# Order of TensorE's work in one step of the token-tile pipeline: the turn of an h tile first, the turn of the rows after gate and up

## The chip, the cores and the metric

The kernel runs on one core of one Trainium2 chip. The metric is the device time of one execution in microseconds (us), the median of several runs.

## What is computed

The input is x, 2048 tokens of 256 values. A first feed-forward net with a low-rank part for each batch row gives c. Then comes a layer of experts on c, and a second feed-forward net with a Fourier part ends the work. The change touches the experts' layer alone, cut here to what it computes:

```python
def bitlinear(x, w):
    xn = rmsnorm(x, BIT_EPS)
    return activation_quant(xn) @ weight_quant(w).T

def bit_mlp(x, gate_proj_w, down_proj_w):
    gate, y = jnp.split(bitlinear(x, gate_proj_w), 2, axis=-1)
    return bitlinear(jax.nn.silu(gate) * y, down_proj_w)

shared_out = bit_mlp(x_flat, shared_gate_w, shared_down_w)
...
for e in range(E):                       # 8 experts, 2 for each token, capacity 320
    routed = routed + w_keep[:, None] * bit_mlp(x_flat, expert_gate_w[e], expert_down_w[e])
return routed + shared_out
```

The hidden rows h = silu(gate) * y (512 values a token) are quantized by a scale of their own row before the down product.

## The kernel before

The program has three stages on one core. The first net and the router end at about 190 us of the span. The experts' layer is a pipeline over 36 tiles of 128 rows, from 190 to 325 us. The second net with the Fourier part takes the rest; it starts with a gather from what the pipeline stored.

Of the 36 tiles (MT), numbers 0 to 15 are the tokens for the shared expert, and 16 to 35 are gathered rows for the 8 experts, 5 tiles for each pair of experts. The middle tile of each five (18, 23, 28, 33) holds rows of two experts, so its gate and up take 8 matmuls in place of 4, and its down product 8 in place of 4.

Every engine has its own program, written out by hand, and executes it in order. The engines meet in semaphores only. The pipeline is a loop over steps i from 0 to 43 on each of them, and in a step an engine works on tiles of different age: tile i, i-1 (FLIP), i-5 (CUT), i-6 (TURN), i-7 (DOWN) and i-8 (OUT). What they do for a tile g:

- PE `q_turn` (line 660): two transposes of the quantized rows into bank 7. They wait until ScalarE has emptied that bank (q_tc).
- ACT `q_copy` (969): copies the turned rows from bank 7 to q_t.
- PE `gate_up` (668): 4 matmuls of 512 columns into two banks. It waits for q_copy of its tile.
- ACT `silu` (960, work at line 967) writes g_sb; DVE `gate_times` (1325) writes the hidden row hf (line 1328) and its greatest value (line 1330); ACT `square` (991, line 994) writes the sum of squares.
- POOL `chain` (1642): for two tiles at a time, seven small operations that make the row's scale. Line 1664 writes the scale that DVE needs.
- DVE `rounded` (1332, line 1334): scales hf and adds the rounding constant (hq1).
- PE `h_turn` (681, line 687): four fp32 transposes of hf into bank 4 or 6. It waits for `rounded`.
- ACT `h_copy` (980, line 989; lines 986 and 987 for a tile of two experts): bank 4 or 6 to h_t.
- PE `down3` (690, line 696): 4 matmuls of 256 columns into bank 5. It waits for h_copy of its tile (h_tc) and, as there is one bank, for `result` of the tile before (y_ok).
- DVE `result` (1336, line 1343 for shared tiles, 1346 for experts): scales bank 5 and adds it to xs, or puts it into ys, which SyncE stores.

ScalarE's order in a step is `silu(i-1)`, `q_copy(i)`, `h_copy(i-6)`, `square(i-1)` (line 997). VectorE's is `result(i-8)`, `rounded(i-5)`, `gate_times(i-1)` (line 1349). In steps 3, 5, ..., 13 a cast of 1.03 us on ScalarE (line 957) and a subtraction of 1.23 us on VectorE (line 1322) are added for the later stage, and in steps 15, 17 and 19 two operations on VectorE (`w_clip`). A step is called long below if it has such an addition.

Of the kernel before, what the change touches and what calls it, by code (L numbers as in the profile page):

```python
# [79 lines left out]
def _program(nc, a, ctx):  # L80
# [206 lines left out]
    FLIP, CUT, TURN, DOWN, OUT = 1, 5, 6, 7, 8  # L287
# [10 lines left out]
    def late(i, lag):  # L298

        return i - lag if 0 <= i - lag < MT else None  # L300
# [172 lines left out]
    def _(pe):  # L473
# [226 lines left out]
        pe.wait_ge(q.w_out, WC)  # L700
        pe.wait_ge(q.built2, 4)
        for i in range(MT + OUT):
            for lag, work in ((0, q_turn), (FLIP, gate_up), (DOWN, down3), (TURN, h_turn)):
                if late(i, lag) is not None:
                    work(late(i, lag))

# [1055 lines left out]
```

## Time and profile before

| | us |
|---|---|
| median of 3 runs (667.13 to 670.63) | 669.1 |
| the profiled execution's own time | 668.88 |
| its span | 667.1 |
| first q_turn to last result, about | 134 |
| PE busy, share of the span | 84% |
| DVE, ACT, POOL busy | 58%, 43%, 28% |
| mean granted clock of TensorE | 0.915 |

The span is the profiled program's from its first to its last instruction; the run's own time is 1.8 us longer. Shares of busy time are means over three stages with different limits, so they say little on the pipeline; the stretch from 190 to 325 us is to be read by itself. A granted clock of 1.00 is 2.4 GHz, and 0.50 is 1.2 GHz. In the profile "idle before <- releaser" names what ended an engine's idle time.

### The profile page before, as it was taken

The page shows a single profiled execution, that of the slowest core. Times are in us where ns is not written, and L with a number is a line of the kernel's source. Part 1 is how long each engine was busy: PE and PEld are TensorE (multiplying, and loading weights), DVE is VectorE, ACT ScalarE, POOL GpSimd, SP SyncE. Part 2 cuts the span into 40 slices and gives each one's busy share as a digit, 9 for nine tenths or more (in the row PEclk, how much of TensorE's full clock was granted, in tenths as well). Part 3 has the DMA queues.
Part 4 walks back from the last instruction along what each step waited for, and adds up shares of the span by engine and source line. Part 5 has one row for each costly group of instructions (what it writes and reads, how often), then busy time and mean ns, then how long its engine had stood idle before and what let it go on. Part 6 is the DMA issues. An engine that isn't in the chain of part 4 may idle for free.

```text
span 667.1 us, 9892 instructions
## 1 busy us (share of the span) xinstructions
PE 560.7 (84%) x3253; PEld 465.7 (70%) x3262; DVE 389.0 (58%) x653; ACT 286.5 (43%) x588; POOL 186.8 (28%) x303
## 2 busy tenths in 40 slices
PE   0699999996746666887359999999999999999993
PEld 0598989895612343454248899878998899878983
DVE  2547878776857767886354552484346553383314
ACT  2355656656137655885223423452244422342210
POOL 2254646504136445664261014000230010000000
PEclk9999999997856978998759999899999999799986
DMA  6633444354602310111443302230232120230000
GB/s 197 209 119 103 146 139 139 91 144 142 203 23 75 99 49 9 36 56 57 139 154 109 127 1 64 78 113 27 77 88 93 63 94 0 64 126 2 32 1 31
DMA packets 31356, 58.68 MB, mean 88 GB/s; under 512 B 7890, under 2 KB 19252, under 8 KB 31188
## 3 DMA queue, kind: packets, MB, share of 16 engines
q1 hardware_dynamic: 26916, 50.50, 23.4%
q0 software_dynamic: 2176, 5.52, 3.3%
q10 hardware_dynamic: 2224, 2.16, 1.0%
q8 instruction: 21, 0.34, 0.2%
q14 instruction: 19, 0.16, 0.1%
HBM read 52.39 MB, written 5.78 MB: 87 GB/s over the span
## 4 chain that ended last, share of the span: by engine, by line
PE 69%; DVE 11%; issue 7%; ACT 6%; POOL 3%; SPq 1%; DMA 1%; DVEq 0%; ACTq 0%; POOLq 0%
PE bank L754 21%; PE bank L728 14%; PE bank L571 8%; PE bank L735 7%; PE bank L546 4%; PE bank L677 3%; PE bank L696 2%; PE bank L781 2%; PE bank L764 2%; ACT g_sb L967 2%; DVE hf L1328 2%; PE bank L687 2%; ACT m_junk L994 1%; DVE wq L1103 1%; PE bank L483 1%
## 5 line engine op out<-in xcount | busy, mean ns | idle before, releaser
L1444 DVE SCALAR_TENSOR_TENSOR ring_lo<-bank,ring_hi 128x512 fp32r<-128x512 f32 x96 | 66.1, 691 | 133.6 <-ACT ring_hi L1049 133.5
L1049 ACT ACTIVATE ring_hi<-bank 128x512 fp32r<-128x512 f32 x96 | 57.2, 598 | 170.6 <-PE bank L728 102.0
L728 PE MATMUL bank<-x_hi,sw 128*128 128x512 f32 x256 | 93.5, 412 | 1.4 <-DVE x_lo L1374 1.4
L754 PE MATMUL bank<-ring_hi,sw 128*128 128x512 f32 x256 | 92.1, 400 | 0.3 <-issue 0.3
L728 PEld LDWEIGHTS bank<-x_hi,sw 128*128 128x128 f32 x256 | 50.4, 197 | 13.5 <-DVE x_lo L1374 1.8
L754 PEld LDWEIGHTS bank<-ring_hi,sw 128*128 128x128 f32 x256 | 49.2, 192 | 13.6 <-issue 2.4
L1694 POOL TENSOR_TENSOR xs<-gat,bias_b 128x1024 f32<-128x1024 f32 (+1 forms) x4 | 9.6, 2392 | 159.5 <-DVE gat L1369 159.5
L728 PE MATMUL bank<-x_lo,sw 128*128 128x512 f32 x128 | 52.3, 409 | 0.0
L754 PE MATMUL bank<-ring_lo,sw 128*128 128x512 f32 x128 | 51.4, 402 | 0.0
L1438 DVE TENSOR_TENSOR tw_lo<-raw,tw_hi 128x1024 fp32r<-128x1024 f32 x32 | 39.1, 1223 | 5.9 <-ACT tw_hi L1043 5.6
L1328 DVE SCALAR_TENSOR_TENSOR hf<-bank,mst,g_sb 128x512 f32<-128x512 f32 x36 | 27.0, 750 | 23.6 <-ACT g_sb L967 23.6
L571 PE MATMUL bank<-w_hi,h_hi 128*128 128x288 f32 x128 | 38.6, 302 | 0.0
L571 PE MATMUL bank<-w_hi,h_lo 128*128 128x288 f32 x128 | 37.8, 295 | 0.0
L571 PE MATMUL bank<-w_lo,h_hi 128*128 128x288 f32 x128 | 37.6, 294 | 0.0
L735 PE MATMUL bank<-x_hi,tw_hi 128*128 128x256 f32 x128 | 36.2, 283 | 0.0
L754 PE MATMUL bank<-ring_hi,tw_lo 128*128 128x256 f32 x128 | 36.2, 283 | 0.0
L754 PE MATMUL bank<-ring_lo,tw_hi 128*128 128x256 f32 x128 | 36.2, 283 | 0.0
L754 PE MATMUL bank<-ring_hi,tw_hi 128*128 128x256 f32 x128 | 36.1, 282 | 0.0
L735 PE MATMUL bank<-x_lo,tw_hi 128*128 128x256 f32 x128 | 36.1, 282 | 0.0
L735 PE MATMUL bank<-x_hi,tw_lo 128*128 128x256 f32 x128 | 35.8, 279 | 0.0
L989 ACT ACTIVATE h_t<-bank,consts 128x512 bf16<-128x512 f32 x32 | 22.0, 688 | 31.0 <-PE bank L687 30.9
L1689 POOL DMA_INDIRECT gat<-y_d,gidx x32 | 31.9, 996 | 10.9 <-issue 8.5
(257 smaller groups left out, 1453.5 us busy)
## 6 DMA issues: line engine op xcount, KB each, us to landing
raw<-in_wi SPq DMA_DIRECT2D x16, 512.0 KB, 3.2
raw<-in_wo SPq DMA_DIRECT2D x16, 512.0 KB, 3.5
w_raw<-in_gT SPq DMA_DIRECT2D x10, 512.0 KB, 4.1
w_odd<-in_gT SPq DMA_DIRECT2D x8, 512.0 KB, 4.3
raw<-in_sw SPq DMA_DIRECT2D x8, 512.0 KB, 3.4
w_raw<-in_dT SPq DMA_DIRECT2D x5, 512.0 KB, 3.2
y_d<-ys SPq DMA_DIRECT2D x20, 128.0 KB, 1.7
x_raw<-in_xT SPq DMA_DIRECT2D x4, 512.0 KB, 6.2
```

The source lines that it names most:

```text
L546: mm(bank[UB[f]][:, :], w[:, k, fs], x[:, k, :], start=n == 0, stop=False, skip_group_check=True)
L571: last = mm(bank[OB[j]][:, 0:UP], h[:, f, j * P:(j + 1) * P], w[:, f, c0:c0 + UP], start=f == 0 and n == 0, stop=False, skip_group_check=True)
L677: last = mm(bank[out_bank][:, :], lhs, w[:, k * 2 * I + c0:k * 2 * I + c0 + I], start=n == 0, stop=n == len(seq) - 1)
L728: last = mm(out[:, :], w[:, k, fs], x[:, k, :], start=m == 0, stop=m == len(seq) - 1)
L735: last = mm(out[:, b * S:(b + 1) * S], w[:, k, fs], x[:, k, b * S:(b + 1) * S], start=b == 0 and m == 0, stop=m == len(seq) - 1, skip_grou ...
L754: last = mm(bank[AC[m]][:, cs], w[:, f, ms], x[:, cs], start=f == 0 and t == 0 and b != 1, stop=f == KF - 1 and t == 2, skip_group_check=True)
L989: fn(h_t[:, g % 2, :, :].rearrange("p k c -> p (k c)"), src, ACT.Identity, bias=NRND).then_inc(q.h_tc, 1)
L1049: fn(ring[st % 3][0][:, :], bank[HB[st % 3]][:, :], ACT.Relu).then_inc(q.h4h, 1)
L1328: stt(hf[:, g % HS, :], bank[YB[g % 2]][:, :], mst[:, 2, g:g + 1], g_sb[:, :], ALU.mult, ALU.mult).then_inc(q.hmul, 1)
L1438: tt(lo, raw[c % 2][:, :], hi.bitcast(F32), ALU.subtract).then_inc(q.tsp, 1)
L1444: stt(lo[:, :], bank[HB[st % 3]][:, :], 0.0, hi[:, :].bitcast(F32), ALU.max, ALU.subtract).then_inc(q.h4l, 1)
L1689: g.indirect_dma_start(gat[:, n, :], None, y_d, bass.IndirectOffsetOnAxis(ap=gidx[:, n:n + 1], axis=0)).then_inc(gath[n // 2], 16)
```

## The change

In every step of the pipeline PE does its four pieces of work in another order. Nothing is added and nothing removed, and no other engine's program is touched.

```diff
@@ -700,7 +700,7 @@
         for i in range(MT + OUT):
-            for lag, work in ((0, q_turn), (FLIP, gate_up), (DOWN, down3), (TURN, h_turn)):
+            for lag, work in ((TURN, h_turn), (FLIP, gate_up), (0, q_turn), (DOWN, down3)):
                 if late(i, lag) is not None:
                     work(late(i, lag))
```

PE in steps 30 and 31 (tile 23, a tile of two experts, has its down product in step 30). The names are bank, operands (id_f and id_b are the identities), with the program's buffer numbers. Before:

```order
L696 MATMUL bank5<-wq_68,h_tb_152 128x256 x4
L687 MATMUL bank4<-id_f_54,hf_149 128x128 x4
L665 MATMUL bank7<-id_b_55,xg_142 128x128 x2
L677 MATMUL bank0<-wq_68,q_t_145 128x512 x2
L677 MATMUL bank1<-wq_68,q_t_145 128x512 x2
L696 MATMUL bank5<-wq_68,h_t_150 128x256 x4
L687 MATMUL bank6<-id_f_54,hf_149 128x128 x4
```

And in the changed kernel:

```order
L696 MATMUL bank5<-wq_68,h_tb_152 128x256 x4
L687 MATMUL bank6<-id_f_54,hf_149 128x128 x4
L677 MATMUL bank0<-wq_68,q_t_145 128x512 x2
L677 MATMUL bank1<-wq_68,q_t_145 128x512 x2
L665 MATMUL bank7<-id_b_55,xg_142 128x128 x2
L696 MATMUL bank5<-wq_68,h_t_150 128x256 x4
L687 MATMUL bank4<-id_f_54,hf_149 128x128 x4
```

Two things moved. Behind the down product of tile 23 stood the turn of tile 24 (bank 4); now it is that of tile 25 (bank 6), a tile sooner. And the turn of the rows (L665) went from ahead of gate and up (L677) to behind them.

PE in the last steps of the pipeline, where only down products (bank 5) and turns (banks 4 and 6) are left. Before:

```order
L696 MATMUL bank5<-wq_68,h_ta_151 128x256 x4
L696 MATMUL bank5<-wq_68,h_tb_152 128x256 x4
L687 MATMUL bank4<-id_f_54,hf_149 128x128 x4
L696 MATMUL bank5<-wq_68,h_t_150 128x256 x4
L687 MATMUL bank6<-id_f_54,hf_149 128x128 x4
L696 MATMUL bank5<-wq_68,h_t_150 128x256 x4
```

And in the changed kernel:

```order
L687 MATMUL bank4<-id_f_54,hf_149 128x128 x4
L696 MATMUL bank5<-wq_68,h_ta_151 128x256 x4
L696 MATMUL bank5<-wq_68,h_tb_152 128x256 x4
L687 MATMUL bank6<-id_f_54,hf_149 128x128 x4
L696 MATMUL bank5<-wq_68,h_t_150 128x256 x8
```

Before, every down product stood right behind the turn of the tile that it multiplies; now the down product of the tile before lies between the two, and the last two stand together behind the last turn.

## Rows read from the trace of the kernel before

**Rows 1.** Stretches: start:end, length, busy of PE, PEld, DVE, ACT, POOL, granted clock.

```profile
191.00:208.90 17.90, 12.21 (x36) 4.11 (x38) 8.72 (x12) 11.46 (x24) 12.73 (x22) 0.50 0.20 55
208.90:309.00 100.10, 73.76 (x443) 44.28 (x449) 77.88 (x132) 70.47 (x164) 54.66 (x122) 0.91 0.17 53
```

**Rows 2.** Timeline, 283 to 290 us: start, length, engine, line, what [idle before].

```profile
283.16 0.47 DVE L1346 TENSOR_SCALAR ys<-bank,mst 128x256 f32<-128x256 f32 x1
283.55 0.48 DVE L1334 TENSOR_SCALAR hf<-hf,mst 128x512 f32<-128x512 f32 x1
...
283.78 0.60 PE L696 MATMUL bank<-wq,h_t 128*128 128x256 bf16 x4 [0.58 <-DVE ys L1346]
...
284.21 0.60 PE L687 MATMUL bank<-id_f,hf 128*128 128x128 f32 x4
...
284.65 0.28 PE L665 MATMUL bank<-id_b,xg 128*128 128x128 bf16 x2
...
284.85 0.69 ACT L989 ACTIVATE h_t<-bank,consts 128x512 bf16<-128x512 f32 x1 [0.67 <-PE bank L687]
...
286.05 0.68 ACT L967 ACTIVATE g_sb<-bank,mst 128x512 f32<-128x512 f32 x1
...
286.76 0.75 DVE L1328 SCALAR_TENSOR_TENSOR hf<-bank,mst,g_sb 128x512 f32<-128x512 f32 x1 [0.54 <-ACT g_sb L967]
...
287.22 0.59 PE L677 MATMUL bank<-wq,q_ta 128*128 128x512 bf16 x2
...
287.55 0.69 DVE L1330 TENSOR_REDUCE mst<-hf 128x1 f32<-128x512 f32 x1
...
288.09 0.59 PE L677 MATMUL bank<-wq,q_ta 128*128 128x512 bf16 x2
...
288.15 0.47 DVE L1346 TENSOR_SCALAR ys<-bank,mst 128x256 f32<-128x256 f32 x1
...
289.15 0.69 ACT L967 ACTIVATE g_sb<-bank,mst 128x512 f32<-128x512 f32 x1 [0.82 <-PE bank L677]
```

**Rows 3.** Costliest groups: h_copy (L989), with the idle time before it.

```profile
L989 ACT ACTIVATE h_t<-bank,consts 128x512 bf16<-128x512 f32 x32 | 22.0, 688 | 31.0 <-PE bank L687 30.9
```

**Rows 4.** Timeline, a step of the start: turn of rows, gate and up.

```profile
197.55 0.39 PE L665 MATMUL bank<-id_b,q_all 128*128 128x128 bf16 x2 [1.04 <-ACT q_t L978]
...
197.74 1.91 PE L677 MATMUL bank<-wq_s,q_t 128*128 128x512 bf16 x4
```

**Rows 5.** Timeline, the last steps of the pipeline.

```profile
310.22 0.47 DVE L1346 TENSOR_SCALAR ys<-bank,mst 128x256 f32<-128x256 f32 x1
...
313.12 1.03 PE L696 MATMUL bank<-wq,h_t 128*128 128x256 bf16 x4 [0.78 <-ACT h_t L989]
...
313.35 0.20 POOL L1664 TENSOR_TENSOR mst<-mst 128x2 f32<-128x2 f32 x1
...
314.19 0.48 DVE L1346 TENSOR_SCALAR ys<-bank,mst 128x256 f32<-128x256 f32 x1 [1.79 <-PE bank L696]
...
323.95 0.61 PE L696 MATMUL bank<-wq,h_t 128*128 128x256 bf16 x4 [0.78 <-ACT h_t L989]
...
324.60 0.48 DVE L1346 TENSOR_SCALAR ys<-bank,mst 128x256 f32<-128x256 f32 x1 [1.34 <-PE bank L696]
```

**Rows 6.** Timeline: casts of three long steps, two steps apart.

```profile
221.68 1.03 ACT L957 CAST sw<-raw 128x1024 fp32r<-128x1024 f32 x1
...
228.94 1.03 ACT L957 CAST sw<-raw 128x1024 fp32r<-128x1024 f32 x1
...
237.57 1.03 ACT L957 CAST sw<-raw 128x1024 fp32r<-128x1024 f32 x1
```

**Rows 7.** Timeline: first and last of seven long waits of PE.

```profile
217.24 0.60 PE L696 MATMUL bank<-wq_s,h_t 128*128 128x256 bf16 x4 [2.84 <-DVE xs L1343]
...
265.26 0.60 PE L696 MATMUL bank<-wq_s,h_t 128*128 128x256 bf16 x4 [2.61 <-DVE xs L1343]
```

**Rows 8.** Groups by line: `rounded`, busy, mean, idle before it.

```profile
L1334 DVE TENSOR_SCALAR hf<-hf,mst 128x512 f32<-128x512 f32 x36 | 17.2, 479 | 0.0
```

## The prediction

> **What bounds the kernel now.** I read first the stretches of the pipeline, then the timeline of two steps in its even part, then the group of h_copy. In 208.9 to 309 us no engine is full: in 100.1 us PE is busy 73.8, VectorE 77.9, ScalarE 70.5 and POOL 54.7, and the granted clock is mostly full, 0.91 [rows 1]. So a ring of waits sets the pace. The timeline shows it: `result` on VectorE starts at 283.16; PE has waited 0.58 us for it and starts the down product at 283.78, then the turn of the next h tile at 284.21; ScalarE has waited 0.67 us for that turn and starts h_copy at 284.85; behind h_copy, in ScalarE's fixed order, come the square and at 286.05 silu, for which VectorE has waited 0.54 us; gate_times starts at 286.76, the greatest value at 287.55, and the next-but-one `result` at 288.15 [rows 2]. The ring takes 288.15 - 283.16 = 4.99 us for two steps. h_copy waited so 19 times, 30.9 us in all [rows 3]; 4 of those are in the last steps, behind 309 us, so 15 lie in the body, one in each pair of steps.
>
> **The change, part by part.** It adds and removes no instruction and no DMA; PE's waits are those of before, in another order, and no other queue is passed. Three things follow.
>
> *1. The body.* PE's round is the same ring of four pieces, but behind a down product there now stands the turn of a tile one younger, and gate and up follow it at once. h_copy no longer needs the turn that is behind the down product of its own step: its turn was done a step ago, so the edge from PE to h_copy leaves the ring. What is late next is gate and up, which stand behind the same down product: `result` to down product 0.62 (283.16 to 283.78), down product to turn 0.43 (to 284.21), turn to gate and up 0.44 (the 284.65 at which the turn of rows stood) [rows 2]. The turn now needs `rounded` of the same step of VectorE: that starts at 283.55 and takes 0.48, so it ends at 284.03; with the 0.15 us from the end of `result` (283.63) to the down product this gives 284.18, beside the 284.21 at which the turn starts anyway. So close, I take 0.04 for it. Gate and up to silu: the one row where silu waits for them at full clock is a tile of two experts, 287.22 to 289.15, 1.93 us; its first four matmuls take 288.09 - 287.22 = 0.87, and a usual tile has four less, so 1.06. Then as now: silu to gate_times 0.71, to the greatest value 0.79, to `result` 0.60. The sum is 0.62 + 0.43 + 0.04 + 0.44 + 1.06 + 0.71 + 0.79 + 0.60 = 4.69 us for two steps, 0.30 less. In long steps the same edge is cut from the same part of the ring. In pairs at half clock gate and up end last already, and what goes is the turn of rows ahead of them, 0.19 us [rows 4]. With 15 pairs at 0.29: **4.3 us**. The bounds are 2.2 (half of the pairs gain nothing) and 5.
>
> Other engines cover it barely, not by much: VectorE's four pieces in a step take 0.39 (283.16 to 283.55), some 0.41, 0.79 and 0.60, thus 2.2 us against the 2.35 of the new pace [rows 2]. The moved turn of rows costs nothing: q_copy stands behind silu, and silu takes 0.69 after gate and up while the turn of rows takes 0.28 [rows 2]. Were that cover gone, a step would cost at most these 0.28 us.
>
> *2. The start.* Up to step 6 there is no turn and no down product. A step goes from gate and up to silu to q_copy to the turn of rows and to gate and up again. q_copy is still in it, the turn of rows (197.55 to 197.74, 0.19 us) is not [rows 4]. Some four steps are bound so; in the others the cast on ScalarE covers it: **0.8 us**, between 0 and 1.2.
>
> *3. The last steps*, when there is no gate and up. Before, each step is down product, turn, h_copy, down product. From `result` of tile 29 at 310.22 to that of tile 35 at 324.60 it takes 14.38 us [rows 5]. Now the turn and h_copy of a tile are done beside the down product and `result` of the tile before, and the ring is `result` to down product to `result`: 0.62 + 0.65 (323.95 to 324.60) = 1.27 us at full clock, 0.62 + 1.07 (313.12 to 314.19) = 1.69 at half [rows 2, 5]. Six such rounds and 0.43 (at half clock 0.83) for tile 33, which has eight matmuls, give 8.05 or 10.97 us. POOL's last scales (L1664, done at 313.55) come 3.33 us after `result` 29 [rows 5]; VectorE wants them for `rounded` of tile 34, between the third `result` (2.54) and the fourth (3.81), so they are just in time. The saving is 6.3 at full and 3.4 at half clock. Before, four of these steps ran at half clock and two at full, and I take the same: 4 x 1.69 + 2 x 1.27 + 0.83 = 10.13, a saving of **4.3 us**.
>
> The sum is 4.3 + 0.8 + 4.3 = 9.4 us. What comes behind the pipeline starts from the last `result` and its store, so all of it reaches the end. From the profiled execution's 668.9 that gives **659.5 us**; the median of the runs shown is 669.1, so the same reference. A measurement of this kernel can tell about 0.5% (3.3 us) from no change.
>
> **The clock**, the one size that rows can't settle. Seven times in the body PE waits 1.7 to 3.1 us ahead of a down product (2.84 at the first, 2.61 at the last) [rows 7], always behind an addition on VectorE. After three of them the clock was at its lower level. Two equal pairs took 7.26 us at 2.4 GHz (221.68 to 228.94) and 8.63 with the lower clock in it (to 237.57), so a fall costs about 1.4 us [rows 6]. The waits stay, shorter by about the 0.3 us. I count as many falls as before; if all vanish, 4.2 us go, if all seven happen, 5.6 come. The Trainium skill (TensorE: Matmul & The Clock Gate, section HAM oscillation) says that a loop in which PE waits between its bursts can fall back to the half rate at every trip. By that rule all seven waits would be followed by a fall, and the sum would be the 665.1 us of the first rival; in the trace of before three of seven were.
>
> **The rivals.**
> *A, more falls of the clock.* PE's waits lie otherwise now, and each of the seven is followed by 1.2 GHz. For it: three were. Against: the waits get shorter and PE's share rises. 659.5 + 4 x 1.4 = 665.1 us.
> *B, the ring shrinks by nothing in the body*, as the turn waits for `rounded` 0.3 us longer than I take, or VectorE, with 2.2 us of work in a step of 2.35, becomes the bound. Then start and end alone gain: 668.9 - 5.1 = 663.8 us. For it: the margin between `rounded` and the turn is under 0.1 us. Against: `rounded` itself had no idle time before it [rows 8].
> *C, slower.* The turn is now the first thing in PE's step, so that a late `rounded` holds gate and up as well; before, gate and up went ahead of it. The place is POOL's chain, two tiles at a time, which `rounded` waits for. In all 36 tiles it came in time [rows 8]. If it were 1 us late in each of the 18 pairs, 18 us would come and 9.4 go: 677.5 us. It decides from 9.4 / 18 = 0.52 us a pair. Against it: each of `rounded`'s waits was covered, with three steps between the chain's start and its use.
>
> **Chances.** The forecast 0.82, A 0.08, B 0.07, C 0.03. The range holds the forecast with its bounds: down by 2.0 for the last steps at full clock and 4.2 for no falls, 653.3; up by 2.1 for the body, 0.9 for the last steps and, for two falls more, 2.8, 665.3, which takes in B and touches A. So 653 to 665.5. Faster by over 0.5% (under 665.8): the forecast, B, and half of A, less 0.06 for surprises of the later stages' clock: 0.87. Within 0.5%: 0.10. Slower: 0.03.
>
> **What would show it.** Step 1: h_copy has no wait for PE in the body, silu waits for PE instead, and two even steps take about 4.7 us. Step 2: gate and up start in steps 1 to 6 right behind q_copy, about 2.95 us apart instead of 3.14. Step 3: from `result` 29 to `result` 35 it takes 8 to 11 us, and down products start 0.62 us after `result`. The clock: as many falls as before. I am wrong if the turn's matmuls show a wait for `rounded` of some tenths in each step (B), or `rounded` an idle time for POOL (C), or if the stretch from 190 us to the last `result`, about 134 us now, is not 7 to 14 us shorter.

## The result, and the profile after

The changed kernel takes 652.2 us (median of 4 runs, 651.01 to 653.29), the kernel before 668.8 us beside it (4 runs): a ratio of 0.975, with a 95% interval of 0.972 to 0.978. That is 16.6 us less, where 9.4 had been forecast; it lies 0.8 us below the range.

The two profiled executions took 668.88 and 651.67 us, 17.2 apart. Three landmarks on VectorE cut this difference: `result` of tile 29, that of tile 35 (the last), and the end of the span.

| us | before | after | difference | forecast |
|---|---|---|---|---|
| start and body, up to `result` 29 | 310.22 | 303.35 | -6.9 | -5.1 |
| last steps, `result` 29 to 35 | 14.38 | 8.87 | -5.5 | -4.3 |
| behind the pipeline | 342.5 | 337.7 | -4.8 | 0 |

**The ring.** Timeline after, one pair of even steps (start, length, engine, line, what, [idle before]):

```profile
277.74 0.47 DVE L1346 TENSOR_SCALAR ys<-bank,mst 128x256 f32<-128x256 f32 x1
278.13 0.48 DVE L1334 TENSOR_SCALAR hf<-hf,mst 128x512 f32<-128x512 f32 x1
278.36 0.60 PE L696 MATMUL bank<-wq,h_t 128*128 128x256 bf16 x4 [0.58 <-DVE ys L1346]
278.59 0.70 ACT L989 ACTIVATE h_t<-bank,consts 128x512 bf16<-128x512 f32 x1
278.79 0.60 PE L687 MATMUL bank<-id_f,hf 128*128 128x128 f32 x4
279.23 1.03 PE L677 MATMUL bank<-wq,q_t 128*128 128x512 bf16 x4
280.29 0.69 ACT L967 ACTIVATE g_sb<-bank,mst 128x512 f32<-128x512 f32 x1 [0.27 <-PE bank L677]
281.02 0.75 DVE L1328 SCALAR_TENSOR_TENSOR hf<-bank,mst,g_sb 128x512 f32<-128x512 f32 x1 [0.24 <-ACT g_sb L967]
...
282.40 0.47 DVE L1346 TENSOR_SCALAR ys<-bank,mst 128x256 f32<-128x256 f32 x1
```

h_copy (L989) starts at 278.59 with no wait, ahead of the turn of 278.79; before, it stood behind its turn with 0.67 us of wait [rows 2]. Now the down product lets the turn go, the turn gate and up, and these silu, which waits for PE. From `result` to `result` it takes 282.40 - 277.74 = 4.66 us (forecast 4.69, before 4.99). The group of h_copy shows it for the whole pipeline, 2.5 us of idle time against 31.0 [rows 3]:

```profile
L967 ACT ACTIVATE g_sb<-bank,mst 128x512 f32<-128x512 f32 x36 | 24.7, 687 | 13.4 <-PE bank L677 13.4
L989 ACT ACTIVATE h_t<-bank,consts 128x512 bf16<-128x512 f32 x32 | 22.5, 702 | 2.5 <-PE bank L687 2.5
```

**The start.** Gate and up of two steps in a row, in the timeline after:

```profile
197.42 1.89 PE L677 MATMUL bank<-wq_s,q_t 128*128 128x512 bf16 x4 [0.83 <-ACT q_t L978]
...
200.35 1.89 PE L677 MATMUL bank<-wq_s,q_t 128*128 128x512 bf16 x4 [0.83 <-ACT q_t L978]
```

They stand right behind q_copy, 2.93 us apart (forecast 2.95). At gate_times of tile 5 this has given 0.7 us. But in the next step the turn, now the first thing in it, meets a `rounded` that comes late (timeline, the same columns):

```profile
208.53 1.23 DVE L1322 TENSOR_TENSOR sw<-raw,sw 128x1024 fp32r<-128x1024 f32 x1 [1.00 <-ACT sw L957]
...
209.67 0.48 DVE L1334 TENSOR_SCALAR hf<-hf,mst 128x512 f32<-128x512 f32 x1
...
210.21 1.12 PE L687 MATMUL bank<-id_f,hf 128*128 128x128 f32 x4 [1.58 <-DVE hf L1334]
```

`rounded` stands behind the subtraction for the later stage, which itself had waited 1.00 us for ScalarE's cast. Gate and up stand behind the turn, and gate_times of tile 6 is 1.4 us later against before than that of tile 5 was. This is rival C's wait, though what is late is VectorE's own queue and not POOL's chain. It occurs once, in the second step that has a turn. What it costs hangs on the clock: in the trace of a kernel that is the same up to the end of the pipeline (the one with n = 16 below, where the last stage is delayed) the turn waits just as long, but at a granted clock of 1.00 (0.50 in this trace), and from gate_times of tile 5 to that of tile 6 it takes 2.42 us, where it took 3.72 in this trace and 2.28 before.

```profile
209.86 0.66 PE L687 MATMUL bank<-id_f,hf 128*128 128x128 f32 x4 [1.58 <-DVE hf L1334]
```

**The clock in the body.** Stretches after (start:end, length, busy of PE, PEld, DVE, ACT, POOL, granted clock, DMA share, GB/s):

```profile
218.03:224.93 6.90, 4.02 (x29) 2.69 (x30) 5.59 (x10) 5.42 (x12) 3.71 (x8) 1.00 0.24 82
...
238.72:245.60 6.88, 4.19 (x30) 2.90 (x32) 6.54 (x12) 4.43 (x10) 4.51 (x8) 1.00 0.25 79
245.60:252.50 6.90, 4.27 (x33) 2.90 (x31) 6.59 (x12) 4.53 (x11) 5.65 (x10) 1.00 0.05 10
252.50:260.00 7.50, 4.65 (x34) 3.00 (x33) 6.33 (x11) 4.38 (x10) 5.05 (x10) 1.00 0.09 20
260.00:270.00 10.00, 9.31 (x54) 5.92 (x53) 8.36 (x16) 7.34 (x18) 6.04 (x13) 0.83 0.03 7
```

and those of before, in which three falls lie:

```profile
217.24:224.50 7.26, 4.19 (x28) 2.46 (x29) 5.58 (x10) 5.21 (x11) 3.49 (x8) 1.00 0.28 82
...
231.80:240.40 8.60, 5.51 (x29) 3.42 (x30) 5.56 (x10) 5.32 (x11) 3.49 (x8) 0.75 0.26 77
240.40:250.00 9.60, 7.62 (x38) 5.35 (x40) 7.33 (x13) 4.48 (x10) 4.15 (x9) 0.69 0.20 62
250.00:260.00 10.00, 7.22 (x37) 3.62 (x35) 7.70 (x13) 5.64 (x14) 6.10 (x12) 0.83 0.03 7
```

The long pair now takes 6.90 us against 7.26 at the same full clock, and in this trace the three stretches with a lower clock have become one. The long waits of PE are all there, a few tenths shorter than before [rows 7]:

```profile
224.93 0.60 PE L696 MATMUL bank<-wq_s,h_t 128*128 128x256 bf16 x4 [2.73 <-DVE xs L1343]
...
238.72 0.60 PE L696 MATMUL bank<-wq_s,h_t 128*128 128x256 bf16 x4 [2.72 <-DVE xs L1343]
```

They are seven, and the clock stays at 2.4 GHz behind the first six, up to 260 us. That is one execution, though. The delayed kernels with n = 8 and n = 16 below run the same instructions up to the end of the pipeline, with seven long waits at the same places, and in each of their traces the clock fell four times. Three of the four stretches for n = 16 (the same columns):

```profile
216.38:224.62 8.24, 5.38 (x28) 3.35 (x29) 5.58 (x10) 5.32 (x11) 3.70 (x8) 0.83 0.23 74
...
231.52:238.88 7.36, 5.53 (x29) 3.62 (x29) 5.59 (x10) 5.33 (x11) 3.70 (x8) 0.77 0.26 85
...
245.53:252.99 7.46, 5.53 (x28) 3.56 (x29) 6.34 (x11) 4.55 (x11) 5.34 (x10) 0.77 0.06 16
```

So the one fall in place of three is not shown to be the new order's doing. The Trainium skill (TensorE: Matmul & The Clock Gate, section HAM oscillation) says that a loop in which PE waits between its bursts can drop to half rate at each trip; the loop in its example waits some 3 to 5 us for a DMA, longer than any wait here. With these shorter ones, one of seven was followed by a lower clock in this trace, three before and four with n = 16: it can happen, and is not the rule.

Tile by tile, by gate_times of before and after, the 6.9 us are: 0.7 in the start; 1.4 lost at tile 6; 0.37 in each of two long pairs (tiles 8 to 11); 2.15 in the seven even pairs of tiles 22 to 35, 0.31 each; and between (tiles 12 to 21) 4.8, of which the ring, at the same 0.3 to 0.37 a pair, makes 1.7; the other 3.1, what is left, I put down to the clock. So start and ring 0.7 + 1.7 + 2.15 = 4.6, clock 3.1, and 1.4 lost.

**The last steps.** Timeline after, from `result` 29 to `result` 35:

```profile
303.35 0.47 DVE L1346 TENSOR_SCALAR ys<-bank,mst 128x256 f32<-128x256 f32 x1
...
304.61 0.48 DVE L1346 TENSOR_SCALAR ys<-bank,mst 128x256 f32<-128x256 f32 x1 [0.39 <-PE bank L696]
...
305.24 1.01 PE L696 MATMUL bank<-wq,h_t 128*128 128x256 bf16 x4 [0.23 <-DVE ys L1346]
...
306.28 0.48 DVE L1346 TENSOR_SCALAR ys<-bank,mst 128x256 f32<-128x256 f32 x1 [0.80 <-PE bank L696]
...
312.22 0.48 DVE L1346 TENSOR_SCALAR ys<-bank,mst 128x256 f32<-128x256 f32 x1 [0.78 <-PE bank L696]
```

The first and the last round take the 1.26 us that the full clock gives (forecast 1.27), the second, at half clock, 1.67 (forecast 1.69). Only two of the six were slow, not four, so 8.87 us came out and not 10.13.

**Behind the pipeline** the same instructions run. Two of its pieces differ in time. They are cut at the starts of its third and its fourth pass through L764; first before, then after:

```profile
571.92:644.44 72.52, 71.73 (x417) 63.13 (x415) 32.55 (x49) 21.56 (x34) 0.00 (x0) 0.95 0.16 52
644.44:667.10 22.66, 10.78 (x56) 10.40 (x56) 7.73 (x16) 1.42 (x3) 0.00 (x0) 0.60 0.07 23
```

```profile
559.12:628.47 69.35, 68.56 (x417) 60.67 (x415) 32.54 (x49) 21.58 (x34) 0.00 (x0) 1.00 0.16 54
628.47:649.90 21.43, 9.53 (x56) 9.13 (x56) 7.73 (x16) 1.43 (x3) 0.00 (x0) 0.68 0.07 24
```

417 matmul records in both, 3.2 us more at a clock of 0.95 than at 1.00; then 1.2 us more at 0.60 than at 0.68. That is 4.4 of the 4.8 us.

### The profile page after: what moved, and what is told of

Same layout as the page of the kernel before. It is cut to its first block, busy times and chain, and to the rows that moved or that the text cites. A ratio compares the mean times of both kernels' runs of the same rounds, so it can differ in the third digit from the quotient of the medians.

```text
span 649.9 us, 9892 instructions
## 1 busy us (share of the span) xinstructions
PE 550.1 (85%) x3253; PEld 462.8 (71%) x3262; DVE 391.6 (60%) x653; ACT 287.1 (44%) x588; POOL 190.7 (29%) x303
## 4 chain that ended last, share of the span: by engine, by line
PE 70%; DVE 12%; issue 7%; ACT 5%; POOL 4%; SPq 1%; DMA 1%; DVEq 0%; ACTq 0%; POOLq 0%
PE bank L754 21%; PE bank L728 14%; PE bank L571 8%; PE bank L735 7%; PE bank L546 4%; PE bank L677 4%; PE bank L696 2%; PE bank L781 2%; PE bank L764 2%; DVE hf L1328 1%; PE bank L687 1%; ACT g_sb L967 1%; DVE wq L1103 1%; PE bank L483 1%; POOL gat L1689 1%
## 5 line engine op out<-in xcount | busy, mean ns | idle before, releaser
L728 PE MATMUL bank<-x_hi,sw 128*128 128x512 f32 x256 | 92.2, 406 | 1.4 <-DVE x_lo L1374 1.4
L728 PEld LDWEIGHTS bank<-x_hi,sw 128*128 128x128 f32 x256 | 49.4, 193 | 13.3 <-DVE x_lo L1374 1.8
L728 PE MATMUL bank<-x_lo,sw 128*128 128x512 f32 x128 | 51.8, 404 | 0.0
L1150 DVE SCALAR_TENSOR_TENSOR h_lo<-bank,h_hi 128x512 fp32r<-128x512 f32 x32 | 22.1, 689 | 19.3 <-ACT h_hi L852 19.3
```

Of the source, the lines that this page charges most:

```text
L728: last = mm(out[:, :], w[:, k, fs], x[:, k, :], start=m == 0, stop=m == len(seq) - 1)
L1150: stt(h_lo[:, f, :], bank[UB[f]][:, :], 0.0, h_hi[:, f, :].bitcast(F32), ALU.max, ALU.subtract).then_inc(q.hl, 1)
```

## Experiments

The theory was that the two moves act apart: the turn opens the ring in body and last steps, the rows give the start. Its rival: most of what was not forecast is the clock, and hangs on where a stage begins and not on the order. All orders below are the one line that the change touches; the edits are shown against the changed kernel. Ratios are to the kernel before in the same job, with 95% intervals.

### One move alone

```diff
-            for lag, work in ((TURN, h_turn), (FLIP, gate_up), (0, q_turn), (DOWN, down3)):
+            for lag, work in ((TURN, h_turn), (0, q_turn), (FLIP, gate_up), (DOWN, down3)):
```

> Order of PE: turn of the h tile, turn of the rows, gate and up, down product; so only the h tile's turn is moved. Theory (the ring through h_copy and the last steps carry the gain): h_copy waits for PE nowhere in the body, an even pair of steps takes 4.8 us (0.1 more than in the changed kernel, for the turn of rows ahead of gate and up), the last steps 8 to 10 us, the run 653 to 656 us. Rival (it is gate and up going ahead of the turn of rows that pays): no better than 665 us.

Measured: 653.5 us, ratio 0.980 (0.978 to 0.983). Beside 667.75 before, that is 14.3 us, nearly all of it, as expected. The group of h_copy stands as in the changed kernel:

```profile
L989 ACT ACTIVATE h_t<-bank,consts 128x512 bf16<-128x512 f32 x32 | 22.4, 700 | 2.4 <-PE bank L687 2.4
```

From gate_times of tile 21 to that of tile 35, seven even pairs with the tiles of two experts among them, a pair takes 5.28 us on average, against 5.18 after and 5.49 before, since the turn of rows is again between turn and gate and up. A plain even pair takes 4.77 us (expected 4.8). Body 110.2 us, last steps 8.03, behind them 337.6.

```diff
-            for lag, work in ((TURN, h_turn), (FLIP, gate_up), (0, q_turn), (DOWN, down3)):
+            for lag, work in ((FLIP, gate_up), (0, q_turn), (DOWN, down3), (TURN, h_turn)):
```

> Order of PE: gate and up, turn of the rows, down product, turn of the h tile; so only the turn of the rows is moved. Theory: the ring through h_copy stays (even pair 5.0 us, h_copy waits about 30 us in all), the start gains under 1 us, the last steps stay at 14.4 us (11 if the clock does not fall there); the run 666 to 669 us. Rival (the rows' turn pays): 660 us or less.

Measured: 662.2 us, 0.994 (0.991 to 0.997), 5.5 us less, more than expected. The ring is as before:

```profile
L989 ACT ACTIVATE h_t<-bank,consts 128x512 bf16<-128x512 f32 x32 | 22.0, 689 | 32.7 <-PE bank L687 32.5
```

Of the 6.5 us by which its profiled execution is shorter, 0.3 are gone at the first gate_times and 1.35 in the body, the last steps take 0.4 more, and 5.3 lie behind the last `result` (337.2 us against 342.5), in the same piece as above:

```profile
569.81:639.18 69.37, 68.58 (x417) 60.66 (x416) 32.54 (x49) 21.57 (x34) 0.00 (x0) 1.00 0.16 54
```

So the last stage can be short with the turn where it was. Its ten runs lay between 660.7 and 668.6 us. The gains of the two moves alone, 14.3 and 5.5 us, add up to more than the two together, as in each trace some 5 us of the gain lie behind the pipeline (337.6 and 337.2 us for 342.5).

### The last steps alone, and all but them

```diff
-            for lag, work in ((TURN, h_turn), (FLIP, gate_up), (0, q_turn), (DOWN, down3)):
+            for lag, work in (((TURN, h_turn), (FLIP, gate_up), (0, q_turn), (DOWN, down3)) if i > MT else
+                              ((0, q_turn), (FLIP, gate_up), (DOWN, down3), (TURN, h_turn))):
```

> The new order from step 37 on alone. Theory: the body as before (result 29 starts at 310 us), the last steps 8 to 11 us instead of 14.4, so the last result 4 to 6 us sooner. What lies behind the last result took 342.5 us before and 337.7 after: if that is only where the clock's falls lie, it will be any value between, with no relation to the order, and the run 658 to 665 us; if the shorter end causes it, it is 338 us again.

Measured: 658.3 us, 0.988 (0.984 to 0.992). Last steps 8.91 us, body 115.4 (before 116.1), behind 337.9. The new order in the last steps gives their 5.5 us whatever stood in the body; and its last stage is 4.6 us shorter than in the first trace of before. By what was expected, 338 us again would have spoken for the shorter end as the cause of the short last stage; but the kernel with the rows alone has the long end and 337.2 us, and the delayed ones below have the short end and 342.

```diff
-            for lag, work in ((TURN, h_turn), (FLIP, gate_up), (0, q_turn), (DOWN, down3)):
+            for lag, work in (((0, q_turn), (FLIP, gate_up), (DOWN, down3), (TURN, h_turn)) if i > MT else
+                              ((TURN, h_turn), (FLIP, gate_up), (0, q_turn), (DOWN, down3))):
```

> The new order up to step 36, the old one from 37 on. Theory: result 29 starts 6 to 7 us sooner (303.5 us), of which 5 are the ring and the rest falls of the clock that do not happen; the last steps take 14.4 us (11 without a fall); behind it 338 to 343 us by the clock; the run 656 to 662 us. Rival (all that is beyond the forecast comes from the end): result 29 no sooner than 305.5 us.

Measured: 660.6 us as the median of four runs that lay far apart, from 652.5 to 664.6. The ratio, 0.983 (0.977 to 0.990), goes by the two shortest, and is some 11 us less; the median of all four is 7.2 us less. The profiled execution was the longest, and no stretch of it is used. So this run doesn't size the start and the body by themselves.

### Is the single down bank the ring?

The turn gets one bank and the down product two, so that a down product no longer waits for `result` of the tile before.

```diff
-    QT, GB, YB, HT, DN, RB = 7, (0, 2), (1, 3), (4, 6), 5, 6
+    QT, GB, YB, HT, DN, RB = 7, (0, 2), (1, 3), 4, (5, 6), 6
...
-            need(pe, q.h_tc, g - 1)
+            need(pe, q.h_tc, g)
...
-            need(pe, q.y_ok, g)
+            need(pe, q.y_ok, g - 1)
```

> The changed kernel, with the down product in two banks (5 and 6 by turns) and the h tile's turn in one (4): a down product waits for the result before the last, not for the last. Theory (the ring of the changed kernel is result, down product, turn, gate and up, silu, gate_times): the ring is cut, VectorE (2.2 us a step) is the bound, an even pair takes 4.4 us (4.7 now), a long pair about 5.6 to 6.2 (6.9 now), PE's waits of 2.5 us go; result 29 starts 5 to 8 us sooner than in the changed kernel; the run 643 to 648 us. Rival (VectorE or POOL already bounds the body): no more than 1 us faster than the changed kernel.

Measured: 663.2 us, 0.994 (0.991 to 0.996): the expectation was wrong. The timeline shows a new ring:

```profile
277.12 0.69 ACT L967 ACTIVATE g_sb<-bank,mst 128x512 f32<-128x512 f32 x1 [1.06 <-PE bank L677]
...
277.96 0.70 ACT L989 ACTIVATE h_t<-bank,consts 128x512 bf16<-128x512 f32 x1
...
278.81 0.63 PE L687 MATMUL bank<-id_f,hf 128*128 128x128 f32 x4 [0.74 <-ACT h_t L989]
279.28 1.03 PE L677 MATMUL bank<-wq,q_t 128*128 128x512 bf16 x4
280.34 0.69 ACT L967 ACTIVATE g_sb<-bank,mst 128x512 f32<-128x512 f32 x1 [0.99 <-PE bank L677]
```

The turn now waits for h_copy (0.74 us) as there is one bank, h_copy stands behind silu and q_copy, silu behind gate and up, and these behind the turn: 280.34 - 277.12 = 3.22 us a step. Whether the single down bank is a limit this run can't tell, as it puts another limit in front.

The same banks, with the turn behind gate and up:

```diff
-            for lag, work in ((TURN, h_turn), (FLIP, gate_up), (0, q_turn), (DOWN, down3)):
+            for lag, work in ((FLIP, gate_up), (0, q_turn), (TURN, h_turn), (DOWN, down3)):
```

> As two_banks, but PE's order is gate and up, turn of the rows, turn of the h tile, down product, so that no gate and up stands behind a turn that waits for h_copy. Theory (two_banks was slow by the ring silu, q_copy, h_copy, turn, gate and up through the one bank of the turn, 3.22 us a step; the ring through result is cut in both): an even pair takes 4.4 us, PE's long waits for result go, result 29 starts at 295 to 300 us, the run 642 to 650 us, of which up to 4.4 us by the clock in the last stage. Rival (VectorE or POOL bounds it, or the turn's one bank does still): result 29 no sooner than 303 us.

Measured: 642.5 us, 0.961 (0.959 to 0.964), the fastest of all. `result` starts at 269.86 and 272.05: 2.19 us a step, the pace of VectorE's own pieces. An even pair takes 4.35 us (expected 4.4), a long one 6.57, more than the 5.6 to 6.2 expected of the two banks.

And this order alone, in the changed kernel's banks:

> The changed kernel with the turn of the h tile behind the turn of the rows, ahead of the down product: gate and up, turn of rows, turn of h, down product. Theory (what matters is that the turn of a tile stands ahead of the down product of its step; its place among the rest is worth nothing): 650 to 656 us, even pairs 4.3 to 4.7 us (a turn no longer stands between down product and gate and up in the ring). Rival (the turn must be first in the step): over 658 us.

Measured: 645.3 us, 0.967 (0.964 to 0.970), 7 us less than the change under study, by the same one line. That is under the 650 to 656 us expected: the theory that the turn's place ahead of the down product is worth nothing was wrong. The two banks add 2.8 us to it; how much of that is the clock isn't settled, as the trace here has two falls in the body and that of the two banks none. Its timeline:

```profile
285.93 0.47 DVE L1346 TENSOR_SCALAR ys<-bank,mst 128x256 f32<-128x256 f32 x1
...
286.55 0.60 PE L696 MATMUL bank<-wq,h_t 128*128 128x256 bf16 x4
...
286.98 1.03 PE L677 MATMUL bank<-wq,q_t 128*128 128x512 bf16 x4
...
287.96 0.61 PE L687 MATMUL bank<-id_f,hf 128*128 128x128 f32 x4
288.09 0.47 DVE L1346 TENSOR_SCALAR ys<-bank,mst 128x256 f32<-128x256 f32 x1
...
290.26 0.47 DVE L1346 TENSOR_SCALAR ys<-bank,mst 128x256 f32<-128x256 f32 x1
```

Gate and up follow the down product at once (286.98), and the turn comes a microsecond later beside silu. Two steps now take 290.26 - 285.93 = 4.33 us, 0.33 less than the 4.66 of the changed kernel and not 0.44, as VectorE's own pieces fill them: it is busy for 4.26 of the 4.33 us. In the pair behind a tile of two experts (gate_times of tiles 24 and 25), where VectorE is not full, two steps went from 5.11 to 4.66 us, 0.45 less. This is the test of the prediction's account of the ring: its term "turn to gate and up 0.44" could be taken out by itself, and went in full where no other engine was in the way.

### Does the last stage's time hang on when it begins?

POOL clears a buffer n times ahead of the gather that starts the last stage; nothing else moves. Shown for n = 4:

```diff
+        for k in range(4):
+            nc.gpsimd.memset(gh_b[:, :, :, :].rearrange("p m b c -> p (m b c)"), 0.0).then_inc(q.dly, 1)
+            hold(q.dly, k + 1)
```

> The changed kernel with 4 small POOL operations ahead of the gather that opens the last stage, which start it some 2 us later and do nothing else. Theory (the 4.8 us behind the last result are falls of the clock that lie otherwise by where the stage starts in time): the time behind the last result, less the delay, lies between 337 and 343 us, and not always at 337.7. Rival (it belongs to the new order): 337.7 us plus the delay in every case.

> As the one with 4, with 8 operations (some 4 us): same theories, same numbers.

> As the one with 4, with 16 operations (some 8 us): same theories, same numbers.

Measured: 660.1, 658.5 and 664.8 us, ratios 0.988 (0.985 to 0.991), 0.986 (0.982 to 0.989) and 0.995 (0.992 to 0.998). The stage began 2.96, 4.55 and 8.90 us later. Beside the 652.2 of the changed kernel, measured in another job, the medians (of two, two and seven runs) are 7.9, 6.2 and 12.6 us higher: more than the delay each time, and less for 8 memsets than for 4. Not all of this lies behind the delay: the bodies of the last two took 110.6 us, 1.4 more than the first trace of the changed kernel, with the same instructions. Without the delay, the time behind the last `result` was 342.2, 340.0 and 342.5 us. Here is the piece for n = 4, and for n = 16 it takes 72.52 us; it is the one of before again, with the changed order in the pipeline:

```profile
562.16:634.65 72.49, 71.70 (x417) 63.07 (x415) 32.53 (x49) 21.55 (x34) 0.00 (x0) 0.95 0.15 52
634.65:657.30 22.65, 10.78 (x56) 10.40 (x56) 7.73 (x16) 1.43 (x3) 0.00 (x0) 0.61 0.07 23
```

What the three levels of this stage go with can be read from its thirteen traces (the one with the new order up to step 36 is left out here too). The stage opens at half clock, the clock rises, and some 80 us behind the stage's first L728 it falls for the first time. In the first trace of after and then of before:

```profile
410.90:414.20 3.30, 3.30 (x10) 2.52 (x9) 0.69 (x1) 0.60 (x1) 0.00 (x0) 0.50 0.40 142
423.90:427.20 3.30, 3.30 (x10) 2.53 (x9) 0.69 (x1) 0.60 (x1) 0.00 (x0) 0.50 0.35 134
```

| first L728 to the first fall, us | first L728 to the end of the span, us | traces |
|---|---|---|
| 78.1, 78.2 | 321.3, 321.4 | two banks with the turn first; delayed, n = 8 |
| 78.4 to 80.3 | 318.3 to 319.3 | after, twice; rows alone; last steps alone; turn alone; turn behind the rows, in both sets of banks |
| 80.4 to 80.6 | 323.7 to 323.8 | before, first; delayed, n = 4 and 16 |
| 81.2 | 321.1 | before, second |

0.2 us more to the first fall (80.3, 80.4), and the stage is over 4 us longer. No trace is an exception, whichever order PE had in the pipeline. That the distance is the cause is not shown; the delays moved it and the level together.

### Both kernels once more

The two kernels without an edit, for a second trace of each.

> The changed kernel once more, to see how its time spreads. Theory (the last stage has two or three levels by the clock's falls, 4.4 us apart): runs between 650 and 657 us. Rival (the new order brings the lower level by itself): all runs within 2.5 us, 651 to 653.5.

> The kernel before once more, for a second trace of it. Theory: result 29 minus the first gate_times 115 to 116.5 us, the last steps 11 to 15 us, the time behind the last result anywhere from 337 to 343 us. Rival (its 342.5 us belongs to the old order): 342 to 343 us again.

Measured: 652.4 us (648.95 to 654.71), 0.977 (0.975 to 0.980), and 667.5 us (663.6 to 668.0), 0.999 (0.997 to 1.001). The rivals of both expectations are out: the six runs of after spread over 5.8 us and not 2.5, the lowest of them 1 us under the 650 expected, and behind the last `result` the kernel before took 339.7 us and not 342 to 343 again. The stretches of the last steps, before and then after:

```profile
310.69:325.87 15.18, 10.46 (x48) 7.03 (x48) 4.47 (x11) 3.71 (x8) 2.77 (x7) 0.58 0.15 52
```

```profile
301.91:309.93 8.02, 5.90 (x44) 4.13 (x44) 4.56 (x11) 3.60 (x8) 2.76 (x7) 1.00 0.24 83
```

At full clock the new last steps take 8.02 us, and in four other kernels with the turn ahead of the down product 8.02 to 8.03; the prediction's formula had said 8.05. Behind the last `result` lay 337.3 us after and 339.7 before, where the first trace of before had 342.5.

| profiled execution, us | body (first gate_times to `result` 29) | falls of the clock in it | last steps | behind, less a delay |
|---|---|---|---|---|
| before, twice | 116.1, 115.1 | 3, 3 | 14.4, 15.2 | 342.5, 339.7 |
| rows alone | 114.8 | 4 | 14.8 | 337.2 |
| last steps alone | 115.4 | 3 | 8.9 | 337.9 |
| after, twice | 109.2, 107.8 | 1, 0 | 8.9, 8.0 | 337.7, 337.3 |
| turn alone | 110.2 | 1 | 8.0 | 337.6 |
| delayed by 2.96, 4.55, 8.90 | 109.1, 110.6, 110.6 | 1, 4, 4 | 8.9, 8.0, 8.0 | 342.2, 340.0, 342.5 |

The falls are counted in the granted clock of each trace, from the end of the start's stretch at half clock on (at 213 to 216 us in the two traces of after; at 209 and 210 us for n = 16 and 8, so that the first of their four, at 216 and 217 us, comes where the other two have just risen). The changed order had none, one, one, four and four of them in the body; with four falls each it takes 110.6 us, and the kernel with the rows alone moved 114.8.

## Why the prediction was right and wrong

What failed are the terms of the clock. The last steps were priced with four rounds at half clock (4.3 us; 5.5 and 7.2 measured), the falls in the body were taken as many as before (one for three in the first pair, 3.1 us), and what lies behind the pipeline was put at nothing, in the sum and in the range (4.8 and 2.4 us measured). The range's lower end, 653.3 us, already held full clock in the last steps and no fall in the body; it held nothing for the last stage, and the 652.2 us lie below it.

**Step 1, the body: the ring was right, and the clock in it was not.** The edge from PE to h_copy left the ring, gate and up became what is late, and the pair took 4.66 us for 4.69. The 4.3 us were 4.6 measured; long pairs gain a little more (0.37) than even ones (0.31). Taking the turn out of the ring as well, in the order with the turn behind the rows, cut the pair to 4.33, and to 0.45 us less where VectorE isn't full: the account of this ring is shown by an experiment and not by the trace alone. What failed in this step is the sentence "I count as many falls as before". There was one in place of three, worth 3.1 us. One pair of traces doesn't make this the order's work: the same instructions had no fall in the second trace of the changed kernel, and one, four and four in the delayed kernels, whose delay comes behind the pipeline. The gain of the order stands without it: all four traces with an old-order body took 114.8 to 116.1 us (three or four falls), and all those of the changed order or of the turn alone 107.8 to 110.6, those with four falls included.

**Step 2, the start: right in size**, 0.7 us for 0.8. What it didn't hold is the 1.4 us at tile 6, where the turn waits for `rounded`. It is the wait of rival C with another piece to blame: C had named POOL's chain, and it was the subtraction ahead of `rounded` on VectorE. C had been priced for every pair or for none, and this came in one step. The 1.4 us are themselves in part the clock's: with the same wait at full clock the step took 2.42 us, 0.14 more than before.

**Step 3, the last steps: the mechanism and its formula were right, the size was not.** 6.3 us of saving at full clock and 3.4 at half were the ends. I took the clock as it was before, four rounds at half. But the clock went with the order here: the old order leaves PE idle between turn, h_copy and down product, and its last steps took 14.4, 15.2 and 14.8 us; the new one closes these gaps, all rounds but two ran at 2.4 GHz, in the second trace all, and in all eight traces with the turn ahead of the down product in these steps and one down bank they took 8.0 to 8.9 us. That the closed gaps are what kept the clock up is argued, and no run separates them from the order. The saving was 5.5 in the first pair of traces and 7.2 in the second (15.18 to 8.02). So 1.2 to 2.9 us of the miss lie here, and the value should have been taken from the end at full clock.

**"All of it reaches the end": right for the transfer, wrong as a sum.** What was saved ahead did arrive; on top came 4.8 us (of the 17.2 of the profiled pair) that were priced at nothing. They are not tied to the order. The old order has the short stage (337.2, 337.9) and the middle one (339.7), and the changed order has the long one (342.2, 342.5) as soon as the stage is merely begun 3 or 9 us later. They go with where the first fall of the clock lies in the stage: 78.4 to 80.3 us behind its start in all the short ones, 80.4 to 80.6 in the long. How much of the 16.6 us between the medians is of this kind the runs don't settle: in the second pair of traces it was 2.4 us.

The miss of the first pair, 17.2 against 9.4, is thus 4.8 behind the pipeline, 1.2 in the last steps, 3.1 for the clock of the body, 0.3 for its ring, and the other way 1.4 at tile 6 and 0.1 in the start; that is 7.9 for the 7.8 missed. Nearly all of it is the clock; of this the last steps are the order's, while the 3.1 us of the body and the 4.8 behind the pipeline came out otherwise with the same instructions. They may still go with the order in part, by the times at which it starts these stretches: the medians of the two kernels lay 16.6 us apart in one job and 15.8 in another, with ten runs of after in all, none over 654.7 us. No run settles that. Rival A (more falls) did not come in this pair, though four of its seven falls did in two delayed kernels, and B (the body gains nothing) didn't occur: `rounded` held the even turns by nothing.

Open: why the first fall of the last stage lies where it does, why the stage's length changes so sharply with it, and how often each of the three levels comes.

## What to carry to other kernels

In a pipeline with a fixed order on each engine, write down the ring of one pair of steps, look for the piece that stands between two members of it without need, and put it behind the one that the next engine waits for: here the same four pieces on PE took 668, 652 or 645 us by their order, and 642 with one bank moved. When a change closes the gaps of PE in a stretch, price it at full clock too and not only at the clock that it had: the last steps were the one clock term that went with the order. Where long waits stay, as in the body, one trace doesn't give the number of falls: take several of each kernel before a fall is put down to a change. And hold part of the range for the clock of later stages that the change doesn't touch; a second trace of the kernel before would have shown 2.8 us there.

## What was not expected of the hardware

- A stage of the same instructions took 318.3 to 323.8 us from its first L728 on in thirteen traces, which lie near three levels (318.3 to 319.3, 321.1 to 321.4, 323.7 to 323.8). The level goes with the distance from there to the first fall of the clock: at 80.3 us the stage is short, at 80.4 over 4 us longer. The long level differs from the short one in two pieces: 72.5 for 69.35 us at a mean granted clock of 0.95 for 1.00, and 22.7 for 21.4 at 0.60 for 0.68.
- Delaying that stage by 3.0 us cost 7.9 in the median, by 4.6 only 6.2 (two runs each).
- The same instructions with seven long waits of PE at the same places (1.4 to 2.8 us each) had 0, 1, 1, 4 and 4 falls of the clock in five traces. The body took 107.8, 109.2, 109.1, 110.6 and 110.6 us.
